# FFN1's last block run as the others, all masked products in blocks 1 to 6, and four PSUM banks for attention, in a fused FFN, attention, FFN kernel

## The chip, the cores and the metric

The kernel runs on the 8 cores of one Trainium2 chip. Each core works on 1024 of 8192 tokens and reads all weights; the cores exchange nothing. The metric is the device time in microseconds (us) of the slowest core. A core has TensorE (PE, matmul and transposes into the 8 banks of PSUM), VectorE (DVE), ScalarE (ACT), GpSimd (POOL) and SyncE (SP); SP, ACT and POOL issue the DMAs, which share 16 DMA engines.

## The reference, cut to what matters

```python
def ffn(x, qweight, scales, scaled_zeros, bias):      # qweight (4096, 32, 128) of 0..15
    w = (qweight * scales + scaled_zeros).reshape(4096, 4096)
    return x @ w.T + bias

def attn(x, w1, w2, b2, sparse_mask):                  # all 4096 x 4096
    a = einsum('ds,td->st', w1, w2) * sparse_mask
    return gelu(x @ a + b2)

x = x + 0.5 * ffn(layernorm(x))      # FFN1
x = x + attn(layernorm(x))           # attention
x = x + 0.5 * ffn(layernorm(x))      # FFN2, the same weights
```

The mask is not zero only in a narrow band, so the product of w1 and w2 is computed as 32 strips of 128 rows by at most 396 columns. These are the masked products.

## The kernel before, in words

**Rows.** A core's 1024 tokens are eight rows j = 0 to 7 of 128 tokens by 4096. hT holds all eight rows, normed and transposed, in bf16. A row passes a layernorm as `front` (sums to mean and variance, VectorE), `root` (a power, POOL) and `norm` (VectorE), then `transposes` (four batches of eight, TensorE) through two PSUM tiles ptr, evicted in turn by VectorE and ScalarE (`evict_t`). `group_sums` and `evict_h` make the sums that the zero points multiply (`zterm`).

**FFN1.** The output has eight blocks of 512 columns, and each block's weights are eight chunks. A chunk's integers are loaded by SP (`q_load`, ring qring of 2) and dequantized by VectorE (`dequant`) into wring, a ring of 12. For blocks 0 to 6 the work of TensorE goes by slots (`slot`, L584 to L602): four slots p a block, each two rows by the whole block, 64 matmuls. ScalarE evicts each piece (`y_evict`) to ypc and stores it to y_d in DRAM.

**Masked products.** `gen(S)` (L615) is 32 or 64 matmuls over w1t and w2t. POOL loads w1 (ring of 2: the tile for S waits until product S - 2 is done), the mask and w2 (ring of 5), in order. VectorE masks a product (`mask_gen`), ScalarE stores it to at_d in DRAM, and SP loads all 32 at once as at_sb. The table GEN_AFTER says how many products stand behind each slot: 28 in blocks 1 to 6 and 4 in block 7.

**Block 7.** It is not run in slots. `f1(j, q)` is a quarter of row j's piece, 8 matmuls. Rows 0 to 2 stand between the last products, rows 3 and 4 ahead of attention, row 5 inside the attention of rows 0 and 1, rows 6 and 7 inside that of rows 3 and 4. Its result stays in PSUM, and `evict_f1` adds it to columns 3584 to 4095 of the row in SBUF.

**Rows for attention.** Three buffers (rowq, roww, rowd) hold rows j, j + 1 and j + 2. `row_load` (SP) brings x, and `acc_row` (POOL, L488) adds y_d's 3584 columns to it by an accumulating DMA. ScalarE's `square_main` and `square_last` give the sum of squares for the second layernorm. roww lies over chunks of wring.

**Attention of a row** is eight pieces b of 512 columns (`attn`, L652). Each goes through one of two banks: TensorE writes it, ScalarE applies GELU in place, VectorE adds it to the row (`add`), and the piece after the next may start. ScalarE squares each quarter of the finished row for the third layernorm (`square3`). The row is stored to x2_d. Between the pieces TensorE runs `f2(j - 2, q)`, FFN2's block with the same weights as FFN1's block 7, for a row that has passed the third layernorm. Its result goes through y7p, two buffers.

**FFN2's other seven blocks** (`main_piece`, L692) run for all rows, chunk by chunk. The order of all work is written out by hand for each engine (L716 to L807 for TensorE); nothing is scheduled.

Of the kernel before, what the change touches and what calls it, by code (L numbers as in the profile page):

```python
# [5 lines left out]
F32 = mybir.dt.float32  # L6
# [90 lines left out]
def _squares():  # L97
    out = [("m", 0), ("l", 0), ("m", 1), ("l", 1)]
    for j in range(8):
        out.append((3, j, 0))  # L100
        if 1 <= j <= 6:
            out.append(("m", j + 1))
        if j == 1:
            out.append(("l", 2))
        out.append((3, j, 1))
        if 2 <= j <= 6:
            out.append(("l", j + 1))
        out += [(3, j, 2), (3, j, 3)]
# [50 lines left out]
def build_nc():  # L159
# [14 lines left out]
    y_d = nc.dram_tensor("y_d", [TCORE, 3584], F32).ap()  # L174
# [25 lines left out]
    y7_ld = semn("y7_ld", 2)  # L200
    st_y7 = semn("st_y7", 2)
# [13 lines left out]
    dv_f1 = sem1("dv_f1")  # L215
# [17 lines left out]
    def at(name, cols, dt, size, where=None):  # L233
        if where is None:
# [39 lines left out]
    row = [at("rowq", D, F32, 4, q_off), at("roww", D, F32, 4, w_off + 16384),  # L274
           at("rowd", D, F32, 4, dyn + 25600)]
    hrow2 = at("hrow2", D, BF16, 2, dyn + 63168)
    y7p = at("y7p", 2 * 512, F32, 4, dyn + 41984)
    hrow3 = at("hrow3", D, BF16, 2, dyn + 50176)
# [17 lines left out]
    def y7piece(j):  # L296
        return y7p[:, (j % 2) * 512:(j % 2) * 512 + 512]

# [10 lines left out]

    def f1_bank(j):  # L310
        return psb[j % 4][:] if j not in (4, 5) else psg[j - 4][:]

    def f27_bank(j):
        return psb[2 + j % 2][:] if j % 4 < 2 else psg[j % 2][:]
# [6 lines left out]
    with es:  # L321
# [6 lines left out]
        def _(sync):  # L328
# [24 lines left out]
            def row_load(j):  # L353
# [3 lines left out]
                elif j == 1:  # L357
                    sync.wait_ge(w_rel, 56)
                elif j == 2:
# [7 lines left out]
            def y7_load(j):  # L367

                if j == 0:
                    sync.wait_ge(pe_gen, 32)  # L370
# [3 lines left out]
                sync.dma_start(out=y7piece(j), in_=x2_d[j * 128:(j + 1) * 128, 3584:]  # L374
                               ).then_inc(y7_ld[j % 2], 16)

            def o_load(k, j):
# [3 lines left out]
                if n == 12:  # L381
                    sync.wait_ge(ln_norm, LNS[3, 5] + 1)
                    sync.wait_ge(st_x2[2], 16 * 2)
# [22 lines left out]
            row_load(1)  # L406
# [3 lines left out]
            for k in range(2):  # L410
                sync.wait_ge(st_at[k], 16 * 16)
# [894 lines left out]
```

## Time and profile before

| | us |
|---|---|
| median of 3 runs | 1513.65 (1509.15 to 1514.6) |
| profiled execution | 1515.51 |
| its span on the slowest core | 1513.9 (all cores: 1492.7 to 1513.9) |
| TensorE busy | 1299.8 |
| VectorE busy | 518.5 |
| ScalarE busy | 243.8 |
| POOL busy | 96.2 |
| DMA moved | 328.45 MB |

Times in all rows are us from the start of that span, durations are us, and "mean ns" is that of one instruction. A row of the timeline merges like instructions that follow each other; what stands in brackets is the idle time of the engine before it and what ended it. L12 is line 12 of the kernel before. PEclk is the granted share of TensorE's clock.

### The profile page before, as it was taken

The page shows a single profiled execution, that of the slowest core. Times are in us where ns is not written, and L with a number is a line of the kernel's source. Part 1 is how long each engine was busy: PE and PEld are TensorE (multiplying, and loading weights), DVE is VectorE, ACT ScalarE, POOL GpSimd, SP SyncE. Part 2 cuts the span into 40 slices and gives each one's busy share as a digit, 9 for nine tenths or more (in the row PEclk, how much of TensorE's full clock was granted, in tenths as well). Part 3 has the DMA queues.
Part 4 walks back from the last instruction along what each step waited for, and adds up shares of the span by engine and source line. Part 5 has one row for each costly group of instructions (what it writes and reads, how often), then busy time and mean ns, then how long its engine had stood idle before and what let it go on. Part 6 is the DMA issues. An engine that isn't in the chain of part 4 may idle for free.

```text
span 1513.9 us, 19245 instructions; the slowest of 8 cores (1492.7 to 1513.9 us)
## 1 busy us (share of the span) xinstructions
PE 1299.8 (86%) x7456; PEld 672.6 (44%) x7456; DVE 518.5 (34%) x635; ACT 243.8 (16%) x368; POOL 96.2 (6%) x149
## 2 busy tenths in 40 slices
PE   1678999789699869895975778898999999999998
PEld 1444445345345335443443344454544444444444
DVE  3663421212212212212111245455445444344441
ACT  6541000000000000000001254455400000000000
POOL 2020000100100000000000001111000000000000
PEclk9989999899899989997987878998999999999999
DMA  9989999999999999999998675674468756756731
GB/s 277 311 220 241 262 210 224 230 203 226 232 218 216 236 220 226 216 219 215 211 230 176 169 226 163 183 211 145 188 211 292 272 228 226 270 195 225 252 147 56
DMA packets 74599, 328.45 MB, mean 217 GB/s; under 512 B 8138, under 2 KB 17362, under 8 KB 47888
## 3 DMA queue, kind: packets, MB, share of 16 engines
q0 software_dynamic: 15440, 99.83, 36.3%
q1 hardware_dynamic: 36032, 175.88, 36.2%
q10 hardware_dynamic: 23040, 51.52, 9.0%
q8 instruction: 62, 1.02, 0.3%
q14 instruction: 25, 0.20, 0.1%
HBM read 343.78 MB, written 51.51 MB: 261 GB/s over the span
## 4 chain that ended last, share of the span: by engine, by line
PE 57%; DMA 31%; DVE 4%; issue 4%; ACT 3%; POOL 0%; SPq 0%; ACTq 0%; DVEq 0%; POOLq 0%
DMA w1t<-w 14%; PE psb L710 13%; PE psb L598 11%; DMA qring<-qw 9%; PE psg L628 7%; PE psg L710 6%; PE ptr L710 6%; DMA xrow<-xp 4%; PE psb L671 3%; PE psb L686 2%; DVE wring L833 2%; DMA rowq<-y_d 2%; PE psg L686 1%; DMA rowd<-xn 1%; PE ptr L561 1%
## 5 line engine op out<-in xcount | busy, mean ns | idle before, releaser
L833 DVE TENSOR_TENSOR wring<-qring,s_sb 128x2048 bf16<-128x2048 int32 x120 | 274.0, 2290 | 465.1 <-DMA qring<-qw 457.0
L598 PE MATMUL psb<-wring,hT 128*128 128x512 bf16 x1664 | 365.6, 380 | 7.3 <-DVE wring L833 5.7
L628 PE MATMUL psg<-w2t,w1t 128*128 128x400 bf16 (+4 forms) x1408 | 197.8, 305 | 79.0 <-DMA w1t<-w 79.0
L598 PEld LDWEIGHTS psb<-wring,hT 128*128 128x128 bf16 x1664 | 162.5, 98 | 202.1 <-issue 10.7
L710 PE MATMUL psb<-wring,hT 128*128 128x512 bf16 x896 | 205.9, 379 | 1.7 <-DVE wring L833 1.7
L628 PEld LDWEIGHTS psg<-w2t,w1t 128*128 128x128 bf16 x1408 | 132.0, 104 | 147.2 <-issue 100.7
L561 PE MATMUL ptr<-idg,hrow 128*128 128x128 bf16 x768 | 65.0, 244 | 91.6 <-DVE hT L893 45.1
L710 PEld LDWEIGHTS psb<-wring,hT 128*128 128x128 bf16 x896 | 87.5, 98 | 107.8 <-issue 2.1
L1122 ACT ACTIVATE ypc<-psb 128x512 f32<-128x512 f32 x56 | 33.4, 597 | 600.1 <-PE psb L581 513.6
L710 PE MATMUL psg<-wring,hT 128*128 128x512 bf16 x448 | 107.0, 379 | 0.0
L710 PE MATMUL ptr<-wring,hT 128*128 128x512 bf16 x448 | 107.0, 379 | 0.0
L561 PEld LDWEIGHTS ptr<-idg,hrow 128*128 128x128 bf16 x768 | 54.7, 110 | 103.3 <-issue 99.5
L938 DVE TENSOR_TENSOR atst<-psg,mkt 128x400 bf16<-128x400 f32 (+1 forms) x32 | 18.0, 562 | 189.4 <-PE psg L628 145.4
L710 PEld LDWEIGHTS psg<-wring,hT 128*128 128x128 bf16 x448 | 43.8, 98 | 53.0
L710 PEld LDWEIGHTS ptr<-wring,hT 128*128 128x128 bf16 x448 | 43.8, 98 | 53.0
L671 PE MATMUL psb<-at_sb,hT 128*128 128x262 bf16 (+1 forms) x480 | 62.1, 274 | 0.0
L1115 ACT ACTIVATE zb<-zf 98x512 bf16<-98x512 f32 x15 | 9.4, 627 | 314.2 <-DMA zf<-zr 310.3
L928 DVE TENSOR_TENSOR opc<-psb,opc 128x512 f32<-128x512 f32 x28 | 19.2, 690 | 106.2 <-PE psb L581 106.2
L648 PE MATMUL psb<-wring,hT 128*128 128x512 bf16 x192 | 47.2, 401 | 7.0 <-DVE wring L833 7.0
L671 PEld LDWEIGHTS psb<-at_sb,hT 128*128 128x128 bf16 x480 | 38.4, 103 | 30.2 <-issue 20.6
L893 DVE COPY hT<-ptr 128x1024 bf16<-128x1024 bf16 x64 | 42.6, 686 | 20.1 <-PE ptr L561 19.9
L1162 ACT ACTIVATE psb<-psb 128x512 f32<-128x512 f32 x64 | 36.2, 576 | 60.9 <-PE psb L671 60.4
(102 smaller groups left out, 792.4 us busy)
## 6 DMA issues: line engine op xcount, KB each, us to landing
qring<-qw SPq DMA_DIRECT2D x120, 1024.0 KB, 11.1
w2t<-w POOLq DMA_DIRECT2D x32, 1024.0 KB, 20.3
w1t<-w POOLq DMA_DIRECT2D x32, 1024.0 KB, 29.6
y_d<-ypc ACTq DMA_DIRECT2D x56, 256.0 KB, 25.3
opc<-x_d SPq DMA_DIRECT2D x56, 256.0 KB, 9.1
y_out<-opc ACTq DMA_DIRECT2D x56, 256.0 KB, 2.4
xrow<-xp POOLq DMA_DIRECT2D x5, 2048.0 KB, 20.8
mkt<-mask POOLq DMA_DIRECT2D x32, 200.0 KB, 24.5
```

Of the source, the lines that this page charges most:

```text
L561: ins = t.transpose(ptr[n % 2][:, k * 128:(k + 1) * 128], h[:, c * 128:c * 128 + 128], idg[:, 0:128])
L598: ins = t.matmul(psb[gs[k] % 4][:], hTc(j, c), wch(m, c % 4), start=(c == 0), stop=False)
L628: ins = t.matmul(psg[S % 2][:, col:col + n * 16], w1t[:, (S % 2) * 4096 + c * 128:(S % 2) * 4096 + c * 128 + 128], rhs, start=(c == 0 and ...
L648: t.matmul(out, hTc(j, c), wch(m, c % 4), start=(c == 0), stop=False)
L671: ins = t.matmul(psb[n % 2][:, lo - 512 * b:hi - 512 * b], hTc(j, S), at_sb[:, o:o + hi - lo], start=False, stop=(k == len(parts) - 1))
L686: ins = t.matmul(out, hTc(j, c), wch(56 + c // 4, c % 4), start=(c == 0), stop=False)
L710: ins = t.matmul(out, hTc(j, c), wch(m, cc), start=(c == 0), stop=False)
L833: v.tensor_tensor(wring[:, w0:w0 + 2048].rearrange("p (c o) -> p c o", o=512), qring[:, q0:q0 + 2048].rearrange("p (c o) -> p c o", o=512) ...
L893: v.tensor_copy(hT[:, o:o + 1024], ptr[n % 2][:]).then_inc(ev_d, 1)
L928: v.tensor_tensor(opiece(n), f2_bank(j), opiece(n), op=ALU.add).then_inc(dv_f2, 1)
L1122: s.activation(ypiece(n), psb[n % 4][:], AF.Copy, accum_out=sums2[:, 10 * j + ob:10 * j + ob + 1]).then_inc(ac_ev, 1)
L1162: s.activation(psb[n % 2][:], psb[n % 2][:], AF.Gelu).then_inc(ac_gl, 1)
```

## The change

1. GEN_AFTER puts all 32 products in blocks 1 to 6 (24 slots) and none in block 7.
2. Block 7 runs in slots like blocks 1 to 6. y_d has 4096 columns, `acc_row` adds all of them, and `f1`, `evict_f1` and the halves of the square are gone.
3. The last two products are masked straight into at_sb, once product 31 is done; the other 30 are loaded from DRAM.
4. Rows go to rowq, rowd and rowe; the normed rows hrow2 and hrow3 lie over wring's chunks 4 to 7.
5. Attention goes round four banks. `f2` uses the two psg banks, and its results the five ypc pieces. The order of f2's quarters, the adds and the square of the next row within a row of attention is another.
6. POOL issues row 1's accumulate behind row 0's root and not ahead of it.
7. The first layernorm's sum is one instruction over 4096 columns and not two.

```diff
-for _s in range(31):
+for _s in range(32):
     _k = 0
-    if _s >= 4:
-        _k = (_s - 3) * 32 // 27 - (_s - 4) * 32 // 27
+    if 4 <= _s < 28:
+        _k = (_s - 3) * 32 // 24 - (_s - 4) * 32 // 24
...
             def y7_load(j):
-                if j >= 2:
-                    sync.wait_ge(st_y7[j % 2], 16 * (j // 2))
+                n = 64 + j
+                sync.wait_ge(st_yt[n % YS], 16 * (n // YS))
                 sync.wait_ge(st_x2[RPL[j]], 16 * (RNTH[j] + 1))
...
             row_load(0)
-            row_load(1)
             s_load(8)
             zf_load(8)
             sync.wait_ge(pe_gen, 32)
...
+            row_load(1)
             row_load(2)
...
             def acc_row(j):
                 g.wait_ge(row_ld[RPL[j]], 16 * (RNTH[j] + 1))
-                g.wait_ge(st_yt[(48 + j) % YS], 16 * ((48 + j) // YS + 1))
-                g.dma_start(out=row[RPL[j]][:, 0:3584], ...
+                g.wait_ge(st_yt[(56 + j) % YS], 16 * ((56 + j) // YS + 1))
+                g.dma_start(out=row[RPL[j]][:], ...
...
             acc_row(0)
+            root(2, 0)
             acc_row(1)
-            root(2, 0)
             root(2, 1)
             acc_row(2)
...
             def attn(j, b):
-                if n < 2:
-                    t.wait_ge(dv_f1, n + 1)
+                if n < 4:
+                    t.wait_ge(ac_ev, 61 + n)
                 else:
-                    t.wait_ge(dv_at, n - 1)
+                    t.wait_ge(dv_at, n - 3)
-                t.matmul(psb[n % 2][:], ones_bf[q:q + 1, :],
+                t.matmul(psb[n % 4][:], ones_bf[q:q + 1, :],
...
-            for ob in range(1, 7):
+            for ob in range(1, 8):
                 for p in range(4):
                     for q in range(4):
                         slot(ob, p, q)
                     for S in GEN_AFTER[ob, p]:
                         gen(S)
-            for j in range(3):
-                for q in range(4):
-                    f1(j, q)
-                for S in GEN_AFTER[7, j]:
-                    gen(S)
             transposes(2, 0)
-            for j in (3, 4):
-                for q in range(4):
-                    f1(j, q)
...
             for j in range(2, 7):
                 for b in range(4):
                     attn(j, b)
-                    f2(j - 2, b)
+                    if b % 2 == 1:
+                        f2(j - 2, b // 2)
                 transposes(3, j - 1)
-                for b in range(4, 8):
-                    attn(j, b)
-                    if j in (3, 4):
-                        f1(j + 3, b - 4)
-                    if b == 5:
-                        group_sums(3, j - 1)
+                attn(j, 4)
+                attn(j, 5)
+                f2(j - 2, 2)
+                attn(j, 6)
+                attn(j, 7)
+                group_sums(3, j - 1)
+                f2(j - 2, 3)
                 transposes(2, j + 1)
...
+            def mask_last(S):
+                z = min(gen_cols(S)[1] * 16, 396)
+                v.wait_ge(mk_ld[S % 2], 16 * (S // 2 + 1))
+                v.wait_ge(pe_gen, 32)
+                o = (S % 2) * ATW
+                v.tensor_tensor(at_sb[:, S * 396:S * 396 + z], psg[S % 2][:, 0:z], mkt[:, o:o + z],
+                                op=ALU.mult).then_inc(dv_gen, 1)
...
+            def square2(j):
                 s.wait_ge(acc_ld[RPL[j]], 16 * (RNTH[j] + 1))
+                if j == 0:
+                    s.wait_ge(w_rel, 56)
+                elif j == 1:
+                    s.wait_ge(ac_sq, 1)
+                else:
+                    s.wait_ge(pe_tr, BN[2, j - 1, 3] + 1)
+                out = hrow3 if j < 2 else hrow2
+                s.activation(out[:], row[RPL[j]][:], AF.Square, scale=1.0 / 64,
+                             accum_out=sq2[:, j:j + 1]).then_inc(ac_sq, 1)
...
+            square2(0)
             evict_t(2, 0, 1)
             evict_t(2, 0, 3)
-            square_main(1)
-            square_last(1)
+            square2(1)
             for j in range(8):
                 gelu(j, 0)
                 gelu(j, 1)
                 square3(j, 0)
-                if 1 <= j <= 6:
-                    square_main(j + 1)
...
                 if 2 <= j:
                     evict_t(3, j - 1, 1)
                     evict_t(3, j - 1, 3)
-                if 2 <= j <= 6:
-                    square_last(j + 1)
+                if 1 <= j <= 6:
+                    square2(j + 1)
```

TensorE around the last products, before. L628 is a product, L648 a row's piece of block 7 (f1), L581 a zero term, L561 transposes, L661 the start of an attention piece:

```order
862 L648 MATMUL psb<-wring,hT 128x512 x32
863 L581 MATMUL psb<-zb,hsT 128x512
864 L628 MATMUL psg<-w2t,w1t 128x400 x32
865 L628 MATMUL psg<-w2t,w1t 128x272 x32
866 L561 MATMUL ptr<-idg,hrow_74 128x128 x32
867 L648 MATMUL psb<-wring,hT 128x512 x32
868 L581 MATMUL psb<-zb,hsT 128x512
869 L648 MATMUL psg<-wring,hT 128x512 x32
870 L581 MATMUL psg<-zb,hsT 128x512
871 L661 MATMUL psb<-b_bf,ones_bf 128x512
```

The same place after the change, where L605 is a product, L575 a slot, L558 a zero term, L538 transposes and L621 the start of an attention piece:

```order
857 L605 MATMUL psg<-w2t,w1t 128x400 x32
858 L605 MATMUL psg<-w2t,w1t 128x272 x32
859 L575 MATMUL psb<-wring,hT 128x512 x64
860 L558 MATMUL psb<-zb,hsT 128x512 x2
861 L575 MATMUL psb<-wring,hT 128x512 x64
862 L558 MATMUL psb<-zb,hsT 128x512 x2
863 L575 MATMUL psb<-wring,hT 128x512 x64
864 L558 MATMUL psb<-zb,hsT 128x512 x2
865 L575 MATMUL psb<-wring,hT 128x512 x64
866 L558 MATMUL psb<-zb,hsT 128x512 x2
867 L538 MATMUL ptr<-idg,hrow_74 128x128 x32
868 L621 MATMUL psb<-b_bf,ones_bf 128x512
```

Four whole slots now stand between the last product and the first transposes, and nothing of block 7 stands behind these.

POOL behind the last mask load, before. L492 is an accumulate, L479 a root:

```order
122 L492 DMA rowq<-y_d 128x2x1792
123 L492 DMA roww<-y_d 128x2x1792
124 L479 TENSOR_TENSOR st<-st,half 128x1 x2
125 L492 DMA rowd<-y_d 128x2x1792
126 L479 TENSOR_TENSOR st<-st,half 128x1 x2
```

POOL at the same place after the change, where L469 is an accumulate and L456 a root:

```order
122 L469 DMA rowq<-y_d 128x2x2048
123 L456 TENSOR_TENSOR st<-st,half 128x1
124 L469 DMA rowd<-y_d 128x2x2048
125 L456 TENSOR_TENSOR st<-st,half 128x1
126 L469 DMA rowe<-y_d 128x2x2048
```

Row 1's accumulate now stands behind the first root.

## Rows read from the trace of the kernel before

**Rows 1.** The page: its span, DMA by slices, and the matmuls of the products.

```profile
span 1513.9 us, 19245 instructions; the slowest of 8 cores (1492.7 to 1513.9 us)
...
DMA  9989999999999999999998675674468756756731
...
L628 PE MATMUL psg<-w2t,w1t 128*128 128x400 bf16 (+4 forms) x1408 | 197.8, 305 | 79.0 <-DMA w1t<-w 79.0
```

**Rows 2.** Stretches: length, busy us (count) by engine, clock, DMA share, GB/s.

```profile
175.00:813.00 638.00, 548.73 (x3032) 290.51 (x3029) 130.14 (x87) 36.81 (x102) 52.05 (x95) 0.93 1.00 221
813.00:1111.00 298.00, 238.84 (x1744) 135.25 (x1744) 131.94 (x313) 134.47 (x193) 24.47 (x22) 0.87 0.60 177
1111.00:1514.00 403.00, 398.98 (x1848) 180.34 (x1846) 167.89 (x118) 3.78 (x6) 0.00 (x0) 1.00 0.63 220
908.50:1066.50 158.00, 136.88 (x1054) 78.93 (x1052) 81.55 (x202) 82.11 (x119) 16.91 (x14) 0.91 0.59 175
```

**Rows 3.** DMA from 400 to 700 us: queues (packets, MB, share), then issues.

```profile
q0 software_dynamic: 5307, 32.27, 64.1%
q1 hardware_dynamic: 4262, 26.76, 29.9%
...
qring<-qw SPq DMA_DIRECT2D x24, 1024.0 KB, 17.4
...
w1t<-w POOLq DMA_DIRECT2D x14, 1024.0 KB, 34.6
```

**Rows 4.** TensorE's timeline: a slot, products and the first transposes for attention.

```profile
733.06 13.98 PE L598 MATMUL psb<-wring,hT 128*128 128x512 bf16 x64
...
747.31 5.58 PE L628 MATMUL psg<-w2t,w1t 128*128 128x400 bf16 x32
...
802.04 10.96 PE L628 MATMUL psg<-w2t,w1t 128*128 128x400 bf16 x64 [2.64 <-DMA w1t<-w]
826.89 2.96 PE L561 MATMUL ptr<-idg,hrow 128*128 128x128 bf16 x24 [13.89 <-DVE hrow L886]
```

**Rows 5.** DMA from 765 to 790 us: SP's queue (packets, MB, share).

```profile
q1 hardware_dynamic: 314, 4.21, 52.8%
```

**Rows 6.** Groups of instructions: eviction of an FFN1 piece, square of a whole row.

```profile
L1122 ACT ACTIVATE ypc<-psb 128x512 f32<-128x512 f32 x56 | 33.4, 597 | 600.1 <-PE psb L581 513.6 <-DVE atst L938 70.1 <-ACT ypc L1122 16.4
...
L1106 ACT ACTIVATE junk<-xrow 128x4096 bf16<-128x4096 f32 x8 | 28.9, 3617 | 0.7
```

**Rows 7.** ScalarE's timeline: end of row 0's square; GELUs and quarter square.

```profile
821.97 0.19 ACT L1156 ACTIVATION_READ_ACCUMULATOR junk<-rowq 128x1 f32 x1
...
1016.80 1.05 ACT L1162 ACTIVATE psb<-psb 128x512 f32<-128x512 f32 x2
1018.93 1.06 ACT L1167 ACTIVATE junk<-rowd 128x1024 bf16<-128x1024 f32 x1 [1.08 <-DVE rowd L916]
```

**Rows 8.** VectorE's timeline: row 0's norm, and an eviction of row 1's transposes.

```profile
824.23 2.41 DVE L886 TENSOR_SCALAR hrow<-rowq,st 128x4096 bf16<-128x4096 f32 x1 [0.83 <-POOL st L479]
...
870.52 0.69 DVE L893 COPY hT<-ptr 128x1024 bf16<-128x1024 bf16 x1
```

**Rows 9.** The accumulates' line from 850 to 1050 us.

```profile
DMA to landing us min/median/max: 12.8/16.5/20.8
```

**Rows 10.** TensorE's timeline: attention of rows 1, 2, 5, 6, 7, first main matmul.

```profile
873.50 0.38 PE L661 MATMUL psb<-b_bf,ones_bf 1*128 1x512 bf16 x1
...
908.54 0.39 PE L661 MATMUL psb<-b_bf,ones_bf 1*128 1x512 bf16 x1
...
1006.89 0.38 PE L661 MATMUL psb<-b_bf,ones_bf 1*128 1x512 bf16 x1
...
1034.92 0.60 PE L661 MATMUL psb<-b_bf,ones_bf 1*128 1x512 bf16 x1
...
1066.46 0.60 PE L661 MATMUL psb<-b_bf,ones_bf 1*128 1x512 bf16 x1
...
1110.73 3.61 PE L710 MATMUL psb<-wring,hT 128*128 128x512 bf16 x16 [1.66 <-DVE wring L833]
```

More of the change, by code:

```diff
@@ L273, in build_nc @@
     at_sb = at("at_sb", 32 * 396, BF16, 2, dyn)
[L274 to L278, printed above, removed]
+    row = [at("rowq", D, F32, 4, q_off), at("rowd", D, F32, 4, dyn + 25600),
+           at("rowe", D, F32, 4, dyn + 41984)]
+    hrow2 = at("hrow2", D, BF16, 2, w_off + 16384)
+    hrow3 = at("hrow3", D, BF16, 2, w_off + 24576)
     junk = at("junk", 1024, BF16, 2, dyn + 58368)
@@ L308, in hrow_of @@
         return hrow2[:] if l == 2 else hrow3[:]
[L310 to L314, printed above, removed]
     def f2_bank(j):
@@ L410, in _ @@
             for k in range(2):
-                sync.wait_ge(st_at[k], 16 * 16)
-            sync.dma_start(out=at_sb[:].rearrange("p (s t) -> p s t", t=396),
-                           in_=at_d.rearrange("s p t -> p s t")[:, :, 0:396]).then_inc(at_ld, 16)
+                sync.wait_ge(st_at[k], 16 * 15)
+            sync.dma_start(out=at_sb[:, 0:30 * 396].rearrange("p (s t) -> p s t", t=396),
+                           in_=at_d[0:30].rearrange("s p t -> p s t")[:, :, 0:396]).then_inc(at_ld, 16)
+            row_load(1)
             row_load(2)
@@ L441, in _ @@
             for n in range(YS):
-                sync.wait_ge(st_yt[n], 16 * ((56 - n + YS - 1) // YS))
-            for n in range(2):
-                sync.wait_ge(st_y7[n], 16 * 4)
+                sync.wait_ge(st_yt[n], 16 * ((72 - n + YS - 1) // YS))
         @block.gpsimd
@@ L490, in acc_row @@
                 g.wait_ge(row_ld[RPL[j]], 16 * (RNTH[j] + 1))
-                g.wait_ge(st_yt[(48 + j) % YS], 16 * ((48 + j) // YS + 1))
-                g.dma_start(out=row[RPL[j]][:, 0:3584], in_=y_d[j * 128:(j + 1) * 128, :],
-                            accum_op=ALU.add, max_dma_last_dim=7168).then_inc(acc_ld[RPL[j]], 16)
+                g.wait_ge(st_yt[(56 + j) % YS], 16 * ((56 + j) // YS + 1))
+                g.dma_start(out=row[RPL[j]][:], in_=y_d[j * 128:(j + 1) * 128, :],
+                            accum_op=ALU.add, max_dma_last_dim=8192).then_inc(acc_ld[RPL[j]], 16)
             g.wait_ge(cst_ms, 3)
@@ L599, in slot @@
                                        start=(c == 0), stop=False)
-                        if p == 3 and c % 4 == 3 and k == 1:
+                        if ob < 7 and p == 3 and c % 4 == 3 and k == 1:
                             ins.then_inc(w_rel, 1)
@@ L632, in gen @@
                 ins.then_inc(pe_gen, 1)
-            def f1(j, q):
-                out = f1_bank(j)
-                if q == 0:
-                    if j < 4:
-                        t.wait_ge(ac_ev, 53 + j)
-                    elif j < 6:
-                        t.wait_ge(dv_gen, 27 + j)
-                    else:
-                        t.wait_ge(dv_f2, j - 5)
-                for c in range(8 * q, 8 * q + 8):
-                    m = 56 + c // 4
-                    if j == 0 and c % 4 == 0:
-                        t.wait_ge(dq, m + 1)
-                    t.matmul(out, hTc(j, c), wch(m, c % 4), start=(c == 0), stop=False)
-                if q == 3:
-                    zterm(out, 1, j, 7).then_inc(pe_f1, 1)
             def attn(j, b):
@@ L676, in f2 @@
             def f2(j, q):
-                out = f27_bank(j)
-                if q == 0:
-                    if j < 6:
-                        t.wait_ge(dv_f1, j + 3)
-                    else:
-                        t.wait_ge(dv_f2, j - 3)
+                out = psg[j % 2][:]
+                if q == 0 and j >= 2:
+                    t.wait_ge(dv_f2, j - 1)
                 batch_ready(3, j, q)
@@ L1024, in _ @@
             add(1, 1)
+            add(1, 2)
+            add(1, 3)
             front(2, 2)
-            add(1, 2)
+            add(1, 4)
             norm(2, 2)
-            for b in range(3, 8):
+            for b in range(5, 8):
                 add(1, b)
@@ L1190, in _ @@
                 stats(j)
-            for ob in range(7):
+            for ob in range(8):
                 for p in range(4):
```

176 lines of the change are left out of this document (58 added, 118 removed).

## The prediction, made before the changed kernel had run

> **What bounds the kernel now.** Read the page first for its span, the slices of DMA and the row of the masked products [rows 1], then the table of stages [rows 2], then DMA queues and TensorE's timeline inside the first stage, and last the timelines of ScalarE, VectorE and TensorE around attention. From 175 to 813 us the DMA engines are busy 1.00 of the time while TensorE is busy 549 of 638 us [rows 2]: FFN1's blocks 1 to 7 with the 32 masked products are bound by DMA. Who fills it is in [rows 3]: in 300 us the POOL queue (w1, w2, mask) takes 64.1%, so 14 products cost 192 us, 13.7 us each; SP's queue takes 29.9%, so 24 weight chunks cost 3.7 us each. From 813 to 1111 us DMA is busy 0.60, TensorE 239 of 298 us: attention is bound by hand-overs between TensorE, ScalarE and VectorE, with a granted clock of 0.87. From 1111 us TensorE is busy 399 of 403 us at 1.00: the rest of FFN2, which the change leaves alone. So the time moves by whatever moves the first main matmul, now at 1110.7 us [rows 10]. All that follows looks for its new place.
>
> **Products in blocks 1 to 6.** Products move from 27 slots to 24, so each carries 1.33 and not 1.19. That adds no speed where DMA is the bound: the same bytes must land. What changes is what lands beside them. Before, rows 0 and 1 are loaded while the last products' weights come: SP's queue has 52.8% of 25 us there [rows 5], 13.2 us of all engines, and the accumulates behind them share some 6 us more with the last w1 (an estimate: half of the 12 us from their issue to its landing). In the new order both loads stand behind the last block's weights or behind product 31. So the last product's weights land about 19 us earlier. The last product ends at 813 now (802.04 plus 10.96 us for the last two, [rows 4]) and at 794 then. From below TensorE limits it: one slot (14.25 us from 733.06 to 747.31 [rows 4]) and two products of 5.6 us stand behind product 29, and a wait at half clock there costs up to 2 us. Bounds: 786 if nothing but TensorE's order holds the tail, 806 if DMA runs empty in the tail because only two w1 tiles exist. I take 793.
>
> **The last block as the others.** Before, three of its eight rows' pieces are done by 813 and five are spread as fillers into attention. Now all eight stand in one piece: four slots of 14.25 us, 57 us, plus 1 us for the clock after the wait. It ends at 851; call that E. Nothing waits in it: its weights were dequantized before. The load of at_sb, rows 0 to 2 and the first accumulate lie beside it, which is a gain. Product 30 and 31 no longer go through DRAM; that store and reload was on no path any more once 57 us of matmuls stand behind it, so I cost it at nothing. If that cover were gone it would be one landing.
>
> **E to the first attention.** ScalarE is in order, so row 0's square stands behind the last two evictions (597 ns and 194 ns of read-out each, with their stores 2.5 us). The square over 4096 columns takes 3.6 us [rows 6] and 0.2 of read-out; from the end of that (822.16) to norm's start is 2.1 us and to the transposes 2.7 us more [rows 4, 7, 8]. Together E + 11. TensorE then does four batches and four attention pieces, one in each bank, and stops at about E + 21.
>
> **The wait that is new.** POOL now issues row 1's accumulate behind row 0's root, which needs row 0's square; before, both accumulates stood ahead of it. The root comes at E + 8, the accumulate at E + 8.4, and it lands 16.5 us later (12.8 to 20.8, [rows 9]; 4096 columns and not 3584, but an empty DMA, so I keep the median): E + 25. ScalarE waits with row 1's square ahead of every GELU: queued behind it are all GELUs of row 0, and behind those VectorE's adds and TensorE's banks. The first GELU starts at E + 25 + 3.8, so E + 28.7. By the bounds of the landing it is E + 25 to E + 33. Nothing covers it, since the fillers are gone.
>
> **Row 0 and row 1 of attention.** With four banks TensorE is ahead and ScalarE sets the pace: two GELUs, a wait for the add, a square of a quarter, 2.13 + 1.06 = 3.2 us for two pieces [rows 7]. The last add of row 0 comes 11.5 us after the first GELU, and from there to the next row's first piece it is 3.0 us (870.52 to 873.50 [rows 8, 10]): row 1 starts at E + 43. Row 1 took 35.0 us (873.50 to 908.54 [rows 10]). It loses a filler half of 3.6 us and gets a wait for row 2's accumulate, which is issued behind row 1's root at about E + 35.5, lands about E + 53, and has its square behind it: I leave it at 35. Row 2 starts at E + 78.
>
> **Rows 2 to 6.** Before: 157.9 us (908.54 to 1066.46 [rows 10]), of which two rows of last-block filler, 14.2 us (7.1 each, half of a slot's 14.25), so 28.7 a row. Row 5, without filler, took 28.0; row 6, with its accumulate late and the clock down, 31.5 [rows 10]. TensorE alone needs (136.9 - 14.2) / 5 = 24.5 us a row [rows 2]. What four banks do the trace does not show: from below a row is 24.5 (TensorE bound), from above 31.5 (row 6 again). I go by the order: the square of the next row now stands behind the transposes' evictions and ahead of GELU 4, 4 pairs (12.8) + square (3.8) + four evictions (4 to 5) + norm, add and first transposes behind it (7) give 28.6. With 0.7 for the clock I take 29.3, five rows 146.5: E + 224.5. The row now gives back 11.4 us for 14.2 us of filler work gone. Row buffers: y7's load no longer waits for the store two rows back, but the store of x2, the load and the accumulate still go round; the accumulate lands some 3 us ahead of need.
>
> **Row 7 and the last transposes** took 44.3 us (1066.46 to 1110.73 [rows 10]). VectorE's chain through the last norm is the same; the late banks give 0.3. So the first main matmul comes at E + 268.5 = 1119.5, 8.8 us later than now. The first layernorm's sum in one instruction and not two saves 0.3 us on the path of the first rows: 0.5 us. The sum is +8.3 us on the profiled execution's 1515.51 us (span 1513.9), 1523.8. That execution lies 1.9 us over the median of 1513.65 of the runs shown, so the forecast is **1522 us**.
>
> **A rule weighed.** The granted clock, a mean of the levels 1.2 and 2.4 GHz, is 0.87 in attention with its waits and 1.00 after it without any [rows 2]; my sum has 0.7 us a row for it. The Trainium skill (TensorE: Matmul & The Clock Gate, HAM oscillation) says that a loop whose waits are long enough sends TensorE back to the low clock in every round, and that the work after each wait then takes twice as long. That speaks against a change that takes fillers out of attention, and by it the time would be the third rival's; the trace agrees with it in part, since only some rows show the low clock.
>
> **Rivals.**
> 1. *The front part gives back more.* Product 31 ends at 786, and rows take 28.0 as row 5 did: E = 844, then 268.5 - 6.5 = 262, first main matmul 1106, -4.7 us, **1508.5**; with only one of the two it is 1515. For it: DMA at 1.00 up to 813, so each load taken out counts. Against: two w1 tiles only, and a tail of single loads.
> 2. *Faster: four banks make attention TensorE bound.* Place: rows 2 to 6. At 24.5 us a row it saves 4.8 x 5 = 24 us against my sum: 1095.5, **1498**. It decides from 27.6 us a row on (then the sum is at no change). For it: with two banks TensorE can be only two pieces ahead, and VectorE is busy only 82 of the 158 us of these rows [rows 2]. Against: norm, transposes and evictions at a row's end are a chain that no bank shortens, and the square now stands in the middle of ScalarE's row.
> 3. *Slower still: low clock or late accumulates in every row.* 31.5 us a row is +11, and rows 0 and 1 with transposes and attention at half clock and the landing at 20.8 us +8: **1541**. For it: row 6. Against: row 5.
>
> **How the numbers follow.** A measurement here tells 0.5% from no change, 7.6 us: 1506 to 1521. Forecast (within 1514 to 1530) 0.42, two thirds of it above 1521; rival 1 0.24, mostly within; rival 2 0.14, faster; rival 3 0.20, slower. That makes slower 0.48, same 0.34, faster 0.18. The range leaves out the ends of rivals 2 and 3: 1501 to 1540. That it does not do what it says I hold for out: the order shows every move.
>
> **What would show it.** POOL's accumulate of row 1 issued some 8 us after the last block ends, and ScalarE waiting about 8 us in row 1's square with the DMA as releaser (the step is wrong if that square finds its row ready). Product 31 ending at 786 to 798. No product or f1 between that and attention: 57 us of full TensorE. A first attention piece at E + 15, row 1's at E + 43, rows 2 to 6 at 29 us. TensorE's waits for w1 growing in sum from 79 us [rows 1], and its idle in attention growing with them. The forecast is wrong if a row falls under 27.6 us, or product 31 ends before 785.

## The result, and the profile after

The changed kernel takes 1525.28 us (median of 6 runs, 1519.63 to 1612.99) beside 1514.82 us for the kernel before (6 runs, 1509.15 to 1521.77). The ratio is 1.0059, 95% interval 1.0031 to 1.0087: slower by 0.3 to 0.9%. Two of the six executions (1609.04 and 1612.99 us), in which the cores of one die ran slower as they do now and then with any kernel here, are left out of the ratio; the median of the other four is 1522.9 us. The profiled execution of after took 1523.8 us with a span of 1522.2 us; the prediction's sum for it was 1523.8.

The page of after answers to [rows 1]:

```profile
span 1522.2 us, 19178 instructions; the slowest of 8 cores (1509.7 to 1522.2 us)
...
DMA  9989899999999999999979456886468766756741
...
L605 PE MATMUL psg<-w2t,w1t 128*128 128x400 bf16 (+4 forms) x1408 | 191.8, 300 | 93.6 <-DMA w1t<-w 93.6
```

TensorE's wait for w1 has grown from 79.0 to 93.6 us. A slice is 38 us long: DMA falls to 7 at 761 to 799 us, where it was at 9, and to 4 at 837 to 875 us. By stretches, as in [rows 2] (length, busy us and count by engine, clock, DMA share, GB/s):

```profile
175.00:795.00 620.00, 521.75 (x2952) 279.82 (x2951) 130.52 (x85) 36.77 (x102) 49.64 (x93) 0.92 0.99 218
795.00:852.00 57.00, 56.90 (x264) 25.58 (x262) 1.61 (x3) 4.92 (x14) 1.24 (x1) 1.00 0.79 236
852.00:1119.00 267.00, 207.81 (x1576) 123.33 (x1576) 123.67 (x289) 132.28 (x180) 20.37 (x23) 0.82 0.63 185
1119.00:1522.00 403.00, 399.25 (x1848) 180.54 (x1848) 168.24 (x118) 3.78 (x6) 0.00 (x0) 1.00 0.64 220
```

The stage that DMA bounds is 18 us shorter, then come 57 us in which TensorE alone is the bound, and attention takes 267 us where it took 298. The clock in attention fell from 0.87 to 0.82: TensorE idles for 59 us there as before (267.00 - 207.81 and 298.00 - 238.84), but with 1576 matmuls and not 1744. The last stage is 403 us as before, so all of the difference is the place of the first main matmul. TensorE's timeline from the last products to it, to be held against [rows 4, 10]:

```profile
725.17 6.88 PE L605 MATMUL psg<-w2t,w1t 128*128 128x400 bf16 x32 [18.75 <-DMA w1t<-w]
...
785.62 9.28 PE L605 MATMUL psg<-w2t,w1t 128*128 128x400 bf16 x64
...
851.30 0.60 PE L558 MATMUL psb<-zb,hsT 98*128 98x512 bf16 x2
862.69 2.97 PE L538 MATMUL ptr<-idg,hrow 128*128 128x128 bf16 x24 [10.79 <-DVE hrow L833]
...
866.76 0.60 PE L621 MATMUL psb<-b_bf,ones_bf 1*128 1x512 bf16 x1
...
881.60 0.58 PE L621 MATMUL psb<-b_bf,ones_bf 1*128 1x512 bf16 x1 [6.94 <-DVE rowq L856]
...
897.35 0.60 PE L621 MATMUL psb<-b_bf,ones_bf 1*128 1x512 bf16 x1
...
929.50 0.38 PE L621 MATMUL psb<-b_bf,ones_bf 1*128 1x512 bf16 x1
...
1077.44 0.60 PE L621 MATMUL psb<-b_bf,ones_bf 1*128 1x512 bf16 x1
...
1119.12 3.61 PE L667 MATMUL psb<-wring,hT 128*128 128x512 bf16 x16 [1.31 <-DVE wring L782]
```

Product 31 ends at 794.9 and the last block at 851.9. The first of these rows is the last wait for w1: from 725.17 us to the end of the last block TensorE does not stop. Rows 1, 2 and 7 of attention start at 897.35, 929.50 and 1077.44, and the first main matmul stands at 1119.12, where it stood at 1110.73. The new wait is seen on ScalarE, whose timeline around row 0 and row 1's square is this:

```profile
854.33 3.62 ACT L1085 ACTIVATE hrow<-rowq 128x4096 bf16<-128x4096 f32 x1 [0.56 <-ACT ypc L1058]
...
876.45 3.62 ACT L1085 ACTIVATE hrow<-rowd 128x4096 bf16<-128x4096 f32 x1 [8.50 <-DMA rowd<-y_d]
879.97 0.19 ACT L1085 ACTIVATION_READ_ACCUMULATOR hrow<-rowd 128x1 f32 x1
880.06 1.06 ACT L1091 ACTIVATE psb<-psb 128x512 f32<-128x512 f32 x2
...
891.00 1.06 ACT L1096 ACTIVATE junk<-rowq 128x1024 bf16<-128x1024 f32 x1 [3.48 <-DVE rowq L856]
```

and on GpSimd:

```profile
859.36 0.56 POOL L456 TENSOR_TENSOR st<-st,half 128x1 f32<-128x1 f32 x1 [39.42 <-DVE st L815]
859.91 2.84 POOL L469 DMA_DIRECT2D rowd<-y_d  x1
...
982.30 1.20 POOL L469 DMA_DIRECT2D rowe<-y_d  x1 [4.94 <-DMA rowe<-xn]
```

Row 1's accumulate is issued 8.0 us after the last block's end, behind row 0's root. Its square waits 8.50 us for it, and the first GELU, which needed nothing from row 1, starts at 880.06 behind that square.

### The profile page after: what moved, and what is told of

Same layout as the page of the kernel before. It is cut to its first block, busy times and chain, and to the rows that moved or that the text cites. A ratio compares the mean times of both kernels' runs of the same rounds, so it can differ in the third digit from the quotient of the medians.

```text
span 1522.2 us, 19178 instructions; the slowest of 8 cores (1509.7 to 1522.2 us)
## 1 busy us (share of the span) xinstructions
PE 1297.2 (85%) x7456; PEld 675.4 (44%) x7456; DVE 509.5 (33%) x603; ACT 245.0 (16%) x352; POOL 91.0 (6%) x149
## 3 DMA queue, kind: packets, MB, share of 16 engines
q8 instruction: 62, 1.02, 0.3%
## 4 chain that ended last, share of the span: by engine, by line
PE 60%; DMA 25%; DVE 4%; issue 4%; ACT 4%; POOL 0%; SPq 0%; ACTq 0%; DVEq 0%; POOLq 0%
DMA w1t<-w 17%; PE psb L575 16%; PE psb L667 13%; PE psg L605 9%; PE ptr L667 6%; PE psg L667 6%; DMA xrow<-xp 4%; DMA qring<-qw 3%; PE psb L631 3%; PE psg L643 2%; DVE hrow L833 1%; PE ptr L538 1%; PE psb L621 1%; DMA rowd<-y_d 1%; PE psb L590 1%
## 5 line engine op out<-in xcount | busy, mean ns | idle before, releaser
L575 PE MATMUL psb<-wring,hT 128*128 128x512 bf16 x1920 | 419.8, 379 | 6.2 <-DVE wring L782 4.6
L575 PEld LDWEIGHTS psb<-wring,hT 128*128 128x128 bf16 x1920 | 187.6, 98 | 229.8 <-issue 8.1
L605 PE MATMUL psg<-w2t,w1t 128*128 128x400 bf16 (+4 forms) x1408 | 191.8, 300 | 93.6 <-DMA w1t<-w 93.6
L667 PE MATMUL psb<-wring,hT 128*128 128x512 bf16 x896 | 205.9, 379 | 1.3 <-DVE wring L782 1.3
L605 PEld LDWEIGHTS psg<-w2t,w1t 128*128 128x128 bf16 x1408 | 129.4, 103 | 156.8 <-issue 109.1
L538 PE MATMUL ptr<-idg,hrow 128*128 128x128 bf16 x768 | 70.0, 254 | 108.8 <-DVE hrow L833 52.1
L1058 ACT ACTIVATE ypc<-psb 128x512 f32<-128x512 f32 x64 | 38.2, 597 | 694.4 <-PE psb L558 675.8
L667 PEld LDWEIGHTS psb<-wring,hT 128*128 128x128 bf16 x896 | 87.5, 98 | 107.5 <-issue 1.8
L538 PEld LDWEIGHTS ptr<-idg,hrow 128*128 128x128 bf16 x768 | 58.1, 115 | 123.7 <-issue 120.6
L667 PE MATMUL psg<-wring,hT 128*128 128x512 bf16 x448 | 107.0, 379 | 0.0
L631 PE MATMUL psb<-at_sb,hT 128*128 128x262 bf16 (+1 forms) x480 | 68.0, 291 | 0.0
L667 PEld LDWEIGHTS psg<-wring,hT 128*128 128x128 bf16 x448 | 43.8, 98 | 52.9
L667 PEld LDWEIGHTS ptr<-wring,hT 128*128 128x128 bf16 x448 | 43.8, 98 | 53.0
L643 PE MATMUL psg<-wring,hT 128*128 128x512 bf16 x256 | 61.6, 388 | 0.0
L869 DVE TENSOR_TENSOR opc<-psb,opc 128x512 f32<-128x512 f32 x28 | 19.1, 690 | 100.9 <-PE psb L558 100.9
L436 POOL DMA_DIRECT2D w2t<-w x33 | 19.7, 597 | 398.7 <-PE psg L605 398.3
## 6 DMA issues: line engine op xcount, KB each, us to landing
w1t<-w POOLq DMA_DIRECT2D x32, 1024.0 KB, 30.2
```

Source lines behind the costliest of these rows:

```text
L436: g.dma_start(out=w2t[:, o:o + n], in_=w2[b - 1][:, 0:n]).then_inc(w2_ld[b % W2R], 16)
L538: ins = t.transpose(ptr[n % 2][:, k * 128:(k + 1) * 128], h[:, c * 128:c * 128 + 128], idg[:, 0:128])
L575: ins = t.matmul(psb[gs[k] % 4][:], hTc(j, c), wch(m, c % 4), start=(c == 0), stop=False)
L605: ins = t.matmul(psg[S % 2][:, col:col + n * 16], w1t[:, (S % 2) * 4096 + c * 128:(S % 2) * 4096 + c * 128 + 128], rhs, start=(c == 0 and ...
L631: ins = t.matmul(psb[n % 4][:, lo - 512 * b:hi - 512 * b], hTc(j, S), at_sb[:, o:o + hi - lo], start=False, stop=(k == len(parts) - 1))
L643: ins = t.matmul(out, hTc(j, c), wch(56 + c // 4, c % 4), start=(c == 0), stop=False)
```

## The experiments

Ten kernels follow in twelve runs, in three sets at different times: e1, e2, e3 and b2; then b1, e4, e5 and e6; then c0 to c3, of which c0 and c3 are the kernels before and after, and c1 and c2 are b1 and b2 again. The kernel before took 1516.88, 1507.25 and 1500.81 us in the three sets, so a time is read only against the kernel before of its own set. All twelve runs name the same chip, so this is no difference of chips. Where a table gives places, they are medians over the eight cores of one profiled execution, read from TensorE's timelines, and a difference is one of two such medians: P is the end of product 31, E the end of FFN1's last block, T the first transposes of attention, "row 1" the first bias matmul of row 1's attention, M the first main matmul. From M to the end it was 403.0 to 403.6 us on every core of every kernel. One execution of each is thin: after, e1 and e2 are the same kernel up to E, and have P at 791.2, 794.5 and 793.6, so places some 3 us apart are not told apart; between sets P moves by more (after 791.2, c3 781.2).

**e1_acc_first: the new wait alone.** Row 1's accumulate ahead of row 0's root:

```diff
             acc_row(0)
+            acc_row(1)
             root(2, 0)
-            acc_row(1)
```

> The changed kernel with row 1's accumulate again ahead of row 0's root on POOL; all else as changed. Theory (a wait of ScalarE in row 1's square holds every GELU of row 0, 8.5 us, and nothing stands behind it): the accumulate is issued in the last block, the square finds its row ready, the first GELU comes at E + 20 (E = end of the last block) and not E + 28.3, and the first main matmul comes 8 us earlier than in the changed kernel, at about 1111: 1514 to 1516 us, ratio to the kernel before 0.999 to 1.002. Rival (the next wait is right behind, row 0's own transposes and norm or row 2's accumulate): under 3 us of gain, 1520 us or more, ratio 1.004 or more.

Measured: 1517.47 us beside 1516.88, ratio 1.000 (0.9983 to 1.0018). Row 1's square finds its row ready (on e1's slowest core; no idle time before it):

```profile
874.60 3.61 ACT L1085 ACTIVATE hrow<-rowd 128x4096 bf16<-128x4096 f32 x1
```

From E, row 1 comes at 36.6 us and not 45.3, and M at 255.0 and not 264.1. So the wait costs 9 us, and without it the changed kernel is level with the one before, as expected.

**e2_two_banks: the banks alone.** Four banks back to two in attention, at every place where the index is used:

```diff
-                t.matmul(psb[n % 4][:], ones_bf[q:q + 1, :],
+                t.matmul(psb[n % 2][:], ones_bf[q:q + 1, :],
```

> The changed kernel with attention over two banks instead of four; all else as changed. Theory (ScalarE's in-order chain and the norm at a row's end set a row of attention, banks loosen only the start of it): rows 2 to 6 take 1 to 2 us more each than the 29.6 us of the changed kernel, 5 to 10 us in all, 1527 to 1532 us, ratio to before 1.008 to 1.012. Rival (four banks carry the change): a row takes 5 us more, 25 us in all, ratio 1.018 or more. Second rival (banks are worth nothing here): within 2 us of the changed kernel.

Measured: 1530.36 us, ratio 1.0087 (1.0064 to 1.011), with M at E + 265.2 (264.1 with four banks); rows 2 to 6 took 145.5 us in all beside 144.0. The theory's 1 to 2 us a row is not there: 1.5 us over five rows is hardly more than the spread of the kernels with four banks, which took 143.9 to 145.3. The ratio stands 0.0028 above that of after (4 us), with overlapping intervals, so a small gain of four banks can't be ruled out. Rival 2 of the prediction, in which they save 24 us, is out.

**e3_gen27: four products back in the last block.** All else as in after:

```diff
-    if 4 <= _s < 28:
-        _k = (_s - 3) * 32 // 24 - (_s - 4) * 32 // 24
+    if 4 <= _s < 31:
+        _k = (_s - 3) * 32 // 27 - (_s - 4) * 32 // 27
```

> The changed kernel with the products spread over 27 slots as before, 28 in blocks 1 to 6 and 4 in block 7, where slots (7,0), (7,1) and (7,2) are followed by 1, 1 and 2; all else as changed. Theory (blocks 1 to 6 are bound by DMA, so work moved out of the DMA bound stage is laid end to end behind it): the last product ends at 795 to 812, one slot stands behind it, E = 812 to 826 and not 851.7; at_sb's load, rows 1 and 2 and the accumulates lose their cover, so the first GELU of row 0 comes at about 860 and not 880; 1502 to 1510 us, ratio to before 0.992 to 0.997. Rival (it doesn't matter where the products stand, or the lost cover takes all back): first GELU at 875 or later, 1518 us or more.

Measured: 1507.24 us, ratio 0.9917 (0.9894 to 0.994), at or just below the expected 0.992. P is 812.8 and later than in after (791.2), but only 14.3 us of the block stand behind it and not 57: E is 827.0 and not 848.2. From E to M it is 264.3 us, as in after, so the cover that the last block gave to loads and stores was worth nothing beyond its last slot. Three slots of full TensorE, 42.75 us, had been taken out of a stage in which TensorE was waiting for DMA. Put back, they move product 31 by 21.6 us only (by 18.7 beside e1 and e2, of its own set): about half of their length is free there.

**b2_rows_late and b1_gen24: why product 31 came earlier.** The prediction gave it to the loads of rows 0 and 1. Each suspect was put into the kernel before by itself. b2 issues the two loads behind product 31:

```diff
-            row_load(0)
-            row_load(1)
...
+            row_load(0)
+            row_load(1)
```

> The kernel before with the loads of rows 0 and 1 issued behind product 31 and not beside the last products; one look at where product 31 ends. Theory (each transfer taken out from beside the last products' weights makes them land earlier by its own time on all engines, 13 us for the two loads and 6 for the accumulates): product 31 ends at 793 to 799 and not 813, and attention then starts later since the rows come late. Rival (w1's two tiles hold the tail, or the packing into 24 slots did it): product 31 stays at 808 or later.

b1 packs the products in 24 slots, and nothing else:

```diff
-    if _s >= 4:
-        _k = (_s - 3) * 32 // 27 - (_s - 4) * 32 // 27
+    if 4 <= _s < 28:
+        _k = (_s - 3) * 32 // 24 - (_s - 4) * 32 // 24
```

> The kernel before with one edit: the 32 masked products spread over 24 slots (blocks 1 to 6) and not 27. The last block is still split (three of its eight rows' pieces behind the products, five as fillers in attention), and rows 0 and 1 are still loaded beside the last products. Theory A (packing alone moves the products forward, since the weights of the products get a larger share of the DMA engines sooner): product 31 ends some 15 us earlier than in the kernel before (809 in the median of the cores, so about 794), three first-half pieces stand behind it, attention starts no later than before and up to 10 us earlier; total -3 to -10 us (1507 to 1513 beside 1516). Rival B (the loads of rows 0 and 1 behind product 31 were what moved it, as the prediction had it): product 31 moves by less than 5 us here, and the first attention piece stands where it stood or later by the pieces that now come behind the products; total 0 to +5 us.

Measured: b2 1525.95 us in a single execution (before 1516.88), with product 31 at 802.3 in the median of the cores, between the 793 to 799 of its theory and the 808 of its rival (809.0 in the trace of the kernel before that the prediction was read from). b1 has a ratio of 0.996 (0.9945 to 0.9975) and product 31 at 783.9. Since the two stood in different sets, both were run once more side by side with before and after, on the same chip.

> [...] Expected: product 31 ends at 800 to 812 in the median of the cores; it is the base from which the other three are read.

> The kernel before with the products over 24 slots alone (as b1_gen24), beside its base. Theory (packing sets the place of the last product): product 31 ends 14 to 20 us earlier than in c0_before. Rival (the loads of rows 0 and 1 set it): less than 5 us earlier.

> The kernel before with the loads of rows 0 and 1 behind product 31 alone (as b2_rows_late), beside its base. Theory (packing): product 31 ends 3 to 8 us earlier than in c0_before. Rival (loads): 13 to 19 us earlier.

> The kernel after on the same chip. Both parts act here: if they added up, product 31 would end 20 us or more earlier than in c0_before; if what is left is set by TensorE's order, as in c1, it ends as in c1_before_gen24 or up to 3 us earlier, 16 to 20 us earlier than in c0_before. Its last block ends 57 us behind product 31, its first main matmul 264 us behind that.

| medians of 8 cores, us | P | E | T | row 1 | M |
|---|---|---|---|---|---|
| c0_before | 800.5 | 800.5 | 813.8 | 859.4 | 1093.6 |
| c1_before_gen24 | 783.3 | 804.7 | 815.4 | 852.3 | 1084.2 |
| c2_before_rows_late | 790.6 | 790.6 | 823.7 | 868.5 | 1103.0 |
| c3_after | 781.2 | 838.2 | 849.0 | 883.5 | 1103.3 |

(E of the kernels before is the end of the first-half pieces, which c1 has behind the products.) Late row loads alone move P by -9.9 us, between the two expectations (3 to 8 and 13 to 19); packing alone by -17.2; after, which has both beside all its other changes, has -19.3. The 2.1 us between c1 and c3 are within the spread named above. Where the packing gets it from stands in the DMA queues from 500 to 700 us (packets, MB, share of the 16 engines). c0_before, core 1:

```profile
q0 software_dynamic: 3516, 21.42, 64.5%
q1 hardware_dynamic: 2958, 18.74, 29.7%
```

c1_before_gen24, core 1:

```profile
q0 software_dynamic: 3787, 23.22, 68.9%
q1 hardware_dynamic: 2571, 15.95, 25.1%
```

The queue of the products' weights (q0) has 4.4 points more of 200 us and SP's chunks (q1) have 4.6 less. The DMA engines are full in both, but products come 1.33 to a slot, so TensorE comes to a block's chunks later. VectorE's dequantization of the last chunk, c0_before and then c1_before_gen24, shows where they went:

```profile
752.85 2.29 DVE L833 TENSOR_TENSOR wring<-qring,s_sb 128x2048 bf16<-128x2048 int32 x1 [6.29 <-DMA qring<-qw]
```

```profile
771.75 2.29 DVE L833 TENSOR_TENSOR wring<-qring,s_sb 128x2048 bf16<-128x2048 int32 x1 [1.13 <-DMA qring<-qw]
```

19 us later, beside the last products and no longer ahead of them. The row loads, which wait for the last dequantizations, slide with them: issued at 755 in c0 and at 774 in c1 on this core, 4 us before its product 31 ends. So packing contains most of what late loads give, and the two don't add up. In c0 TensorE waits for w1 up to the end; core 1:

```profile
774.36 5.65 PE L628 MATMUL psg<-w2t,w1t 128*128 128x128 bf16 x64 [3.56 <-DMA w1t<-w]
...
789.90 6.99 PE L628 MATMUL psg<-w2t,w1t 128*128 128x400 bf16 x32 [2.77 <-DMA w1t<-w]
```

In the last 40 us before product 31's end these waits come to 6.2 us in c0 (median of the cores) and to none in c1, c2 and c3. In their tails, 760 to 780 us, c1 and c2 (core 1), and after (core 3), show TensorE at 20.00 of 20 us with DMA no longer full:

```profile
760.00:780.00 20.00, 20.00 (x116) 11.14 (x114) 6.79 (x5) 1.38 (x4) 0.00 (x0) 1.00 0.78 266
```

```profile
760.00:780.00 20.00, 20.00 (x134) 11.51 (x133) 1.15 (x2) 0.00 (x0) 2.67 (x5) 1.00 0.69 141
```

```profile
760.00:780.00 20.00, 20.00 (x132) 11.47 (x131) 5.07 (x3) 1.38 (x4) 1.07 (x2) 1.00 0.78 182
```

There TensorE's order of slots and products is the bound, and a load taken away from beside it can't bring product 31 forward.

The columns M say the rest. Packing alone makes the kernel before faster, by 9.4 us, though its first transposes come no earlier (T 815.4, c0 813.8), since three pieces now stand behind the products. It gains behind T: in the kernel before VectorE adds row 2's piece of block 7 ahead of row 1's norm, and row 2's load is issued only behind product 31. These are that add's rows on core 1, c0_before and then c1_before_gen24:

```profile
838.09 0.69 DVE L909 SCALAR_TENSOR_TENSOR rowd<-psb,rowd 128x512 f32<-128x512 f32 x1 [19.29 <-DMA rowd<-xn]
```

```profile
823.18 0.69 DVE L909 SCALAR_TENSOR_TENSOR rowd<-psb,rowd 128x512 f32<-128x512 f32 x1 [11.36 <-DMA rowd<-xn]
```

The wait is 8 us shorter, and row 1 starts 7.1 us earlier; that the one makes the other is read from the order and was not tested. Late row loads alone make it slower by 9.4, since row 0's chain is then uncovered (T is 33 us behind P, not 13). After, which has the packing, is 9.7 slower than before and 19.1 slower than c1: that is the price of everything else in the change.

**e4_gen27_acc, e6_gen27_acc3, e5_gen28: can the two gains be had together?** e4 is e3 with e1's edit, e6 has row 2's accumulate ahead of the roots too, e5 is e3 with 28 slots and nothing of the block behind product 31:

```diff
             acc_row(0)
+            acc_row(1)        # e4, e6
+            acc_row(2)        # e6
             root(2, 0)
```

> The kernel after with two edits together: products over 27 slots (four of them in the last block, as in e3_gen27) and row 1's accumulate issued ahead of row 0's root (as in e1_acc_first). Theory: the two gains stand at different places (e3 moves the end of the last block 21 us forward, e1 takes 9 us out of the time from there to row 1), but the load of row 1 is issued only behind product 31, and that product now ends only 14 us before the last block. The load lands about 10 us behind product 31's end, so the accumulate can go at once, some 7 us ahead of where root lets it go in e3; first GELU at E+22, first main matmul E+257: 6 to 9 us below e3, so a ratio of 0.986 to 0.988 to the kernel before (1496 to 1500). Rival: the accumulate now meets the load of row 2 and of row 1 on the DMA engines and lands hardly earlier; then the ratio stays at e3's 0.9917 within its interval (1504).

> As e4_gen27_acc, and row 2's accumulate also ahead of row 0's and row 1's roots on GpSimd. Theory: in e1_acc_first row 1 had to wait 9 us in its course for row 2's chain, whose accumulate stood behind row 1's root; with it issued early, row 1 takes 24 to 28 us and not 32 to 34, and first main matmul comes 3 to 8 us earlier than in e4: ratio 0.981 to 0.985. Rival: what holds row 1 is row 2's square, which stands in ScalarE's order behind evictions and ahead of GELU 4, and not the landing; or three accumulates side by side land row 1's later by what row 2's brings in (a third of 12 us): then there is no gain over e4, or up to 4 us lost.

> The kernel after with products over 28 slots, so that the last is behind the last slot of the last block and nothing of the block is left behind it (e3_gen27 has 27 slots, with one slot behind). It asks how far the spread should go. Theory (as long as DMA is the bound, each 14 us slot taken into the stage is worth up to 14 us, but the load of row 0 and the last block's stores then stand less covered): E at product 31's end, about 815 to 822, up to 8 us earlier than e3's 827, then E+11 to the transposes if at_sb and row 0 are ready; row 1's load starts only then, so its accumulate is late by about 10 us; the sum is -3 to +5 us to e3, ratio 0.990 to 0.995. Rival (the cover was worth nothing, as in e3): 8 us gained, ratio 0.987.

| | ratio to before (95%) | E - P | T - E | row 1 - E | M - E | M - P |
|---|---|---|---|---|---|---|
| e3_gen27 | 0.9917 (0.9894 to 0.994) | 14.2 | 10.8 | 45.5 | 264.3 | 278.5 |
| e4_gen27_acc | 0.9919 (0.9896 to 0.9942) | 14.3 | 10.8 | 42.7 | 263.8 | 278.1 |
| e6_gen27_acc3 | 0.9901 (0.9877 to 0.9925) | 14.2 | 17.8 | 43.8 | 263.2 | 277.4 |
| e5_gen28 | 0.9944 (0.9919 to 0.997) | 0 | 7.2 | 56.1 | 276.4 | 276.4 |

They can't. The theories of e4 and e6 fell: the gain of 9 us is not there a second time. That of e5 held, with a ratio in its range. The four kernels have the same time from product 31 to the first main matmul within some 2 us. Their GpSimd timelines say why. e4, core 3:

```profile
823.08 1.21 POOL L469 DMA_DIRECT2D rowd<-y_d  x1 [38.90 <-DMA rowd<-xn]
825.30 0.56 POOL L456 TENSOR_TENSOR st<-st,half 128x1 f32<-128x1 f32 x1 [1.01 <-DVE st L815]
```

Row 1's load is issued behind product 31 (804.25 on this core) and lands at 823, so its accumulate goes only some 3 us ahead of where the root would let it. The wait is the same, its releaser is another: e1 could save 9 us only because 57 us of block stood between the load and its use. e6, core 2:

```profile
824.66 1.21 POOL L469 DMA_DIRECT2D rowd<-y_d  x1 [41.43 <-DMA rowd<-xn]
830.77 1.18 POOL L469 DMA_DIRECT2D rowe<-y_d  x1 [4.90 <-DMA rowe<-xn]
831.50 1.02 POOL L456 TENSOR_TENSOR st<-st,half 128x1 f32<-128x1 f32 x1
```

Here row 2's accumulate waits for its load with row 0's root queued behind it: the transposes start 7 us later than in e4 (T - E), and that pays for what row 0 gets faster by (T to row 1 takes 26.0 us and not 31.9). It is the fault of the changed kernel in a mirror, one row's DMA ahead of another row's compute in an in-order queue. e5, core 1, ScalarE:

```profile
840.06 3.62 ACT L1085 ACTIVATE hrow<-rowd 128x4096 bf16<-128x4096 f32 x1 [22.16 <-DMA rowd<-y_d]
```

With no slot behind product 31 the same chain stands bare for 22 us. The lowest ratio is e6's, but it is not told apart from those of e3 and e4. e3 is the simplest kernel that is faster than before and after: by 0.6 to 1.1% than before, more than packing alone (b1, 0.996). A ratio of e3 to after was not measured directly; the quotient 0.9917 / 1.0059 is 0.986.

## Why the prediction came out

**The sign and the size** held: 1522 us forecast, 1525.28 measured, and a first main matmul at 1119.12 where the sum had 1119.5. That the last two agree within 0.4 us is luck: against the sum, E came 0.9 us late, row 1 another 2.5, rows 2 to 6 another 1.4, while row 1 itself was 2.8 shorter and row 7 with the last transposes 2.3 shorter. In the medians of the cores the first main matmul moved by 12.9 us (1099.4 to 1112.3), and by 9.7 from c0 to c3, where the sum had 8.8.

**"That adds no speed where DMA is the bound" is the step that failed.** It is true of the bytes of the whole stage and not of the last product. What ends late matters, and packing changes whose bytes come last: in c1 it moved product 31 by 17.2 us with the row loads' place in the code untouched. The prediction gave all 19 us to the loads and accumulates of rows 0 and 1; by themselves (c2, in which the accumulates are late too, as they wait for the loads) they gave 9.9. The place of product 31, 793 against 794.9, was right with the wrong term in it, which is luck, and packing's own term was set to nothing. Nor was it the landing of the last weights that set the place: the last wait for w1 ended 70 us before product 31 did, and row 0's load was issued at 793.51, when the tail was over. The wrong term hid the useful reading: the forecast took the 57 us behind product 31 as the price of taking its 19 us forward, where e3 shows that three of the four slots cost 21 us at E and bought nothing behind it.

**The last block** took 57.0 us from 794.90 to 851.9, as worked out (57 and 1 for the clock). Its cover for the products' store and reload was enough.

**E to the first attention**: E + 10.8 and E + 14.9, forecast 11 and 15.

**The new wait**: accumulate at E + 8.0 (8.4), row 1's square waiting 8.50 us (about 8), first GELU at E + 28.2 (28.7). e1 puts its whole cost at 9 us.

**Row 0 and row 1.** Row 1 started at E + 45.5 and not 43. The row of 3.48 us above is part of what the step left out: norm(2, 1), 2.50 us of VectorE, stands between row 0's adds 4 and 5. In e1, where row 0 is not held up, ScalarE has a gap of 3.06 us at the same place. Row 1 took 32.2 us (929.50 - 897.35), 2.8 less than the 35 that were left as they were, and pays that back.

**Rows 2 to 6**: 147.9 us (1077.44 - 929.50) against 146.5, but not as five equal rows: 27.9, 27.4, 32.9, 30.2, 29.6 us by their first bias matmuls. The long one is row 4, in which row 5's accumulate waited 4.94 us for its load (in the rows of GpSimd above) and TensorE 7.01 us for that row's norm. In the medians of the cores the five took 28.1, 27.9, 30.0, 29.0 and 29.6 us. The clock differs by row too; row 1, then rows 3 and 5, on core 3:

```profile
897.35:929.50 32.15, 24.41 (x165) 15.24 (x165) 13.55 (x29) 17.25 (x23) 2.31 (x3) 0.56 0.74 233
957.40:984.80 27.40, 22.39 (x199) 13.60 (x198) 15.03 (x37) 16.23 (x22) 2.30 (x3) 1.00 0.77 261
1017.70:1047.90 30.20, 26.48 (x198) 15.12 (x198) 15.21 (x36) 16.50 (x22) 3.81 (x3) 0.84 0.71 210
```

Rows 2 and 3 ran at 1.00, rows 4 to 6 at 0.90, 0.84 and 0.85. So 29.3 us a row, with 0.7 for the clock, was right as a mean only, and no run parts what the clock costs in rows 4 to 6 from what late accumulates cost there. The sign that was to show the forecast wrong, a row under 27.6 us, came in row 3, but what the sum stands on is the mean, and that was 29.6. Rival 3 was the state of some rows and not of every: rows 0 and 1 ran at 0.56 throughout, as it had them, and yet row 2 started at E + 77.6, where the sum had 78.

**Row 7** took 41.7 us, not 44 (1119.12 - 1077.44). TensorE's granted clock was 0.98 there and 0.94 before; why, no experiment asked.

**Rival 1** (the front gives back more, with rows at 28.0) did not come, though two rows of five took 27.4 and 27.9. Its condition for 786, that nothing but TensorE's order holds the tail, was met for 70 us, and product 31 ended at 794.9: the waits for w1 had only moved ahead of the tail.

**TensorE's idle in attention** was to grow and did not: 59 us before and after.

**The clock.** The mean fell from 0.87 to 0.82 in attention without its fillers, and bias matmuls took 0.60 us where the clock is at 1.2 GHz and 0.38 where it is at 2.4 (rows 1 and 2 above). The rule weighed (Trainium skill, TensorE: Matmul & The Clock Gate, HAM oscillation), by which a loop with long enough waits falls back to the low clock in every round, agrees with rows 0 and 1 at 0.56. Row 3 ran at 1.00 with 5 us of waits in it, so not every round of this loop fell back.

## What to carry to other kernels

While a DMA-bound stage lasts, part of TensorE's work in it is free (here half of 42.75 us), and it costs its full length once it stands behind the last transfer: so spread the DMA-fed work to the stage's end and keep only what the next stage's chain needs as cover (here one slot of 14 us did as well as four would, and was not told apart from none). When the same bytes are asked for in another order, sum the bytes up to the one that ends the stage, not over the stage. On an in-order engine, ask of each wait what stands behind it that needs nothing from it; and before moving an issue ahead of a wait, ask whether its own input is there, as a wait taken away can have another of the same length beneath it (e4).

## What the runs showed of the hardware that was not expected

Attention over two PSUM banks and over four took nearly the same time (1.5 us in 145, with 143.9 to 145.3 among kernels with four); that ScalarE's order of GELUs and squares paces a row is the theory of e2 and was not tested by itself. With the DMA engines full in both (share 1.02 and 1.01 from 500 to 700 us), the shares of the queues moved from 64.5 to 68.9% and from 29.7 to 25.1% when nothing but the order of slots and products was changed. TensorE's granted clock was 0.56 over rows 0 and 1 of attention (852 to 929.5 us) and 1.00 over rows 2 and 3, in the same execution. And a whole row's load of 2 MB, 3.7 us of all engines for 1 MB in [rows 3], took 19 us from issue to landing behind product 31 (804.25 to 823.08) with the table of at_sb and row 2's load beside it.
